# One-hot marks of a tally on VectorE: one comparison for eight tiles, or one for each tile from a scalar

## The edit

`mark` compares one tile at a time: `tensor_scalar` with the ramp (128x49, fp32) and one scalar per partition takes the place of `tensor_tensor` with both inputs broadcast to 128x8x49. The scalar is an fp32 copy of `high`, made by ScalarE for eight tiles at a time in four rotating buffers (`whole`). VectorE makes the marks of six tiles before its loop and then one in each turn, six tiles ahead of the target's one-hot; `highed` counts tiles where it counted groups, and TensorE waits for the tile's own mark.

```diff
--- before.py
+++ after.py
@@ -951,6 +951,8 @@
     SIGNS = 12
     LEAD = 8
     HIGHS = 3
+    WHOLES = 4
+    SOON = 6
     CAT = ACCW + 7
     SUMS = 2
     SLOTS = (1, 4)
@@ -999,6 +1001,7 @@
         digits = half[:, :].bitcast(I32).rearrange("p (n q) -> p n q", q=P)
         sign = [sb(f"k_sign{s}", [P, P], BF16) for s in range(SIGNS)]
         hot = [sb(f"k_hot{s}", [P, GROUP, NW], BF16) for s in range(HIGHS)]
+        whole = sb("k_whole", [P, WHOLES, GROUP])
         change = sb("d_change", [P, LOGD - LOGF, P])
         odd = sb("d_odd", [P, 2], I32)
         oddsign = sb("d_oddsign", [P, 1])
@@ -1031,6 +1034,7 @@
         product = ctx.enter_context(nc.psum_tensor("e1_product", [P, BANK], F32))
         signed = sem("k_signed")
         highed = sem("k_highed")
+        wholed = sem("k_wholed")
         tallied = sem("k_tallied")
         emptied = sem("k_emptied")
         flipped = sem("e1_flipped")
@@ -1159,8 +1163,17 @@
                         slot, side = slot + 1, 1 - side
                         yield
 
+            def whole_of(u):
+
+                wait_if(eng, highed, GROUP * (u - WHOLES + 1))
+                eng.activation(whole[:, u % WHOLES, :], b.high[:, GROUP * u:GROUP * (u + 1)], ACT.Copy).then_inc(wholed, 1)
+
             def sign_of(t):
 
+                if t == 0:
+                    whole_of(0)
+                if t % GROUP == 0 and t + GROUP < GT:
+                    whole_of(t // GROUP + 1)
                 wait_if(eng, tallied, t - SIGNS + 1)
                 eng.activation(sign[t % SIGNS][:, :], b.ramp[:, 0:P], ACT.Sign, bias=b.low[:, t:t + 1],
                                scale=1.0).then_inc(signed, 1)
@@ -1436,11 +1449,13 @@
                 if g < TALLIED:
                     eng.tensor_tensor(b.times[:, :], b.times[:, :], sums[g % SUMS][:, CAT:CAT + NW], ALU.add).then_inc(added, 1)
 
-            def mark(u):
-
-                wait_if(eng, tallied, GROUP * (u - HIGHS + 1))
-                eng.tensor_tensor(hot[u % HIGHS][:, :, :], b.ramp[:, 0:NW].unsqueeze(1).broadcast_to([P, GROUP, NW]),
-                                  b.high[:, GROUP * u:GROUP * (u + 1)].unsqueeze(2).broadcast_to([P, GROUP, NW]),
+            def mark(t):
+
+                u, q = t // GROUP, t % GROUP
+                wait_if(eng, tallied, t - HIGHS * GROUP + 1)
+                if q == 0:
+                    eng.wait_ge(wholed, u + 1)
+                eng.tensor_scalar(hot[u % HIGHS][:, q, :], b.ramp[:, 0:NW], whole[:, u % WHOLES, q:q + 1], None,
                                   ALU.is_equal).then_inc(highed, 1)
 
             def mark_group(g):
@@ -1502,13 +1517,14 @@
             summing = 0
             eng.memset(b.times[:, :], 0.0).then_inc(emptied, 1)
             eng.wait_ge(emptied, 1)
-            mark(0)
+            for t in range(SOON):
+                mark(t)
             for t in range(TILES):
                 wait_if(eng, summed, t - ONEHOTS + 1)
                 eng.tensor_scalar(onehot[t % ONEHOTS][:, :], b.ramp[:, 0:P], b.edst[:, EARLY + t:EARLY + t + 1], None,
                                   ALU.is_equal).then_inc(matched, 1)
-                if t % GROUP == 2 and t // GROUP + 1 < TALLIED:
-                    mark(t // GROUP + 1)
+                if t + SOON < GT:
+                    mark(t + SOON)
                 if t % GROUP == 4 and t // GROUP >= 1:
                     add(summing)
                     summing += 1
@@ -1600,7 +1616,7 @@
 
             def tally(t):
                 eng.wait_ge(signed, t + 1)
-                eng.wait_ge(highed, t // GROUP + 1)
+                eng.wait_ge(highed, t + 1)
                 eng.matmul(sums[t // GROUP % SUMS][:, CAT:CAT + NW], sign[t % SIGNS][:, :],
                            hot[t // GROUP % HIGHS][:, t % GROUP, :], start=False, stop=(t % GROUP == GROUP - 1),
                            skip_group_check=True).then_inc(tallied, 1)
```

## The computation

```python
hx = jnp.einsum('ni,rio->rno', x, weight)
msg = hx[edge_type, src]
agg = jax.ops.segment_sum(msg, dst, num_segments=num_nodes)   # 200000 edges, dst sorted, 6250 nodes, 8 relations
node_repr = agg * ALPHA ** 0.5 + h_bias + (x @ loop_weight) * (1.0 - ALPHA) ** 0.5

# attention over 131072 other edges; node numbers from 6250 on are left out
e = jax.nn.leaky_relu(a_src[src] + a_dst[dst], negative_slope=0.2)
denom = jax.ops.segment_sum(jnp.exp(e - e_max[dst]), dst, num_segments=M)
agg = jax.ops.segment_sum(h[src] * alpha[:, :, None], dst, num_segments=M)
```

## Where the time went without the edit

| | |
|---|---|
| profiled execution | 4285.15 us, span 4283.4 us, mean granted TensorE clock 0.918 |
| GpSimd gathers of the stage (L1199), x1040 | 1001.7 us busy, 316.9 us idle before them |
| stage, first gather to last addition | 608.0 to 1933.5 us |
| 607 to 800 us (193 us) | PE 138.25, DVE 138.48, ACT 79.72, GpSimd 146.39 us busy |
| 1000 to 1160 us (160 us) | PE 113.30, DVE 89.65, ACT 53.61, GpSimd 121.92 us busy |
| 1500 to 1700 us (200 us) | PE 168.70, DVE 83.78, ACT 62.32, GpSimd 151.95 us busy |
| tally matmuls (L1604), x1024 | median 188 ns |
| `sign` (L1165), x1024 | median 392 ns |

### Its profile

How to read it: one execution, slowest core, us unless ns; L and a number is a source line. 1 busy time by engine, 2 the same in 40 slices (tenths; PEclk the granted TensorE clock), 3 DMA queues, 4 the chain that set the end, 5 groups by cost and what they waited for, 6 DMA issues and landing times. The chain is left out here.

```text
span 4283.4 us, 74278 instructions
## 1 busy us (share of the span) xinstructions
PE 3654.7 (85%) x19739; PEld 2736.6 (64%) x19739; DVE 2717.2 (63%) x9603; ACT 1744.8 (41%) x4053; POOL 2802.9 (65%) x2913
## 2 busy tenths in 40 slices
PE   5999977777687889886899999968769999996988
PEld 2565544444455557645788888866358888885667
DVE  7866757666544444336455555568978888886862
ACT  4766644333233233324444544436523333333420
POOL 6777667777777777771777777751667767675330
PEclk9999997888899999865899999989879999998988
DMA  8665553333444443531433333346389999993001
GB/s 285 205 208 200 203 179 113 112 110 113 123 129 131 132 120 105 165 104 22 102 70 66 71 66 70 68 115 212 119 301 384 368 364 385 362 383 125 1 1 60
DMA packets 362257, 690.88 MB, mean 161 GB/s; under 512 B 70066, under 2 KB 188224, under 8 KB 355485
## 3 DMA queue, kind: packets, MB, share of 16 engines
q0 software_dynamic: 133184, 338.60, 26.8%
q1 hardware_dynamic: 228671, 347.51, 24.0%
HBM read 572.74 MB, written 113.14 MB: 160 GB/s over the span
## 5 line engine op out<-in xcount | busy, mean ns | idle before, releaser
L1199 POOL DMA_INDIRECT e_ring<-table,erow x1040 | 1001.7, 963 | 316.9 <-issue 172.2
L1650 PE MATMUL e_sums<-e_ring,e_onehot 128*128 128x257 f32 x2080 | 772.1, 476 | 297.0 <-DMA e_ring<-table,erow 250.8
L2749 POOL DMA_INDIRECT t_source<-source_rows,t_index x632 | 605.6, 958 | 206.6 <-issue 157.8
L1650 PEld LDWEIGHTS e_sums<-e_ring,e_onehot 128*128 128x128 f32 x2080 | 363.1, 216 | 528.2 <-issue 288.9
L1762 POOL DMA_INDIRECT e_ring<-table,esrc x544 | 532.4, 979 | 215.9 <-issue 124.7
L1165 ACT ACTIVATE k_sign<-ramp,low 128x128 bf16<-128x128 f32 x1024 | 361.3, 394 | 436.5 <-PE e_sums L1604 417.5
L1847 PE MATMUL e_total<-e_loads,e_times 128*128 128x256 f32 x3072 | 505.4, 301 | 21.1 <-DMA e_loads<-table 16.7
L645 POOL DMA_INDIRECT r_ring<-rows,esrc x400 | 381.2, 953 | 156.4 <-issue 77.8
L1745 ACT ACTIVATE e_times<-e_tally 128x320 fp32r<-128x320 f32 (+4 forms) x640 | 259.8, 426 | 491.4 <-PE e_tally L1831 486.5
L1847 PEld LDWEIGHTS e_total<-e_loads,e_times 128*128 128x128 f32 x3072 | 411.8, 191 | 70.1 <-issue 29.8
L2933 PE MATMUL t_raw<-big,t_w 128*128 128x256 f32 x1600 | 375.8, 389 | 19.2 <-ACT t_hidden L2768 18.6
(11 more groups left out here) (570 smaller groups left out, 6600.2 us busy)
## 6 DMA issues: line engine op xcount, KB each, us to landing
e_loads<-table SPq DMA_DIRECT2D x512, 256.0 KB
table<-stage SPq DMA_DIRECT2D x49, 1024.0 KB
outputs<-first_outputs SPq DMA_DIRECT2D x49, 512.0 KB, 6.5
first_outputs<-t_stage SPq DMA_DIRECT2D x96, 256.0 KB
t_near<-near_rows SPq DMA_DIRECT2D x79, 256.0 KB
e_ring<-table,erow POOLq DMA_INDIRECT x1040, 2.8
table<-n_split SPq DMA_DIRECT2D x49, 256.0 KB, 2.1
t_source<-source_rows,t_index POOLq DMA_INDIRECT x632, 2.5
```

What stands on the lines that cost most here:

```text
L1199: eng.indirect_dma_start(ring[:, t % RING, 0:D], None, table, bass.IndirectOffsetOnAxis(ap=b.erow[:, EARLY + t:EARLY + t + 1], axis=0)).th ...
L1650: eng.matmul(sums[g % SUMS][:, 0:ACCW], onehot[t % ONEHOTS][:, :], ring[:, t % RING, :], start=(t % GROUP == 0), stop=(t % GROUP == GROUP ...
L2749: eng.indirect_dma_start(source[s][:, q, :], None, a.source_rows, bass.IndirectOffsetOnAxis(ap=index[s][:, q:q + 1], axis=0)).then_inc(gat ...
```

## A guess before measuring

The prediction took GpSimd's gathers to bound the relation sums and added VectorE time to stay hidden. It added 2 us of gather lengthening to 4285.5 us, for about 4287 us, range 4279 to 4299 us.

## Measured

New time over old: 0.9973, so close to no change.

The changed kernel takes 4273.86 us (median of 9 runs, 4271.3 to 4282.26) against 4286.22 us for the kernel before (median of 9 runs). The ratio is 0.9973, with a 95% interval of 0.9963 to 0.9982: faster by 0.27%. The profiled execution took 4277.66 us, with a span of 4275.9 us and a mean granted TensorE clock of 0.919.

What follows compares the result with a forecast made beforehand.

Steps and rivals of the forecast that it cites:

- GpSimd's gathers set the pace of the stage: Relation sums: 1040 gathers, 1001.7 us busy plus 316.9 us idle, fill nearly all of 608 to 1932 us.
- The added VectorE time does not reach the end: Relation sums: narrow marks add 1.0 us per group, about 133 us on VectorE; waits and ring absorb it, gathers get nothing.
- The added tensor_scalar marks lengthen gathers by 2 to 3 us: Relation sums: small marks overlapping gathers stretch 1024 short ones, adding 2 to 3 us in all.
- The share behind that term: Gathers beside added marks: each of 1024 was assumed to cost a tenth to a fifth of the 17 ns excess.
- the removed wide comparison was priced at nothing for the gathers: VectorE's 128x392 comparison, 557 ns per eight tiles: its removal got no term for shorter gathers in the sum.
- the 17 ns between the gathers' mean and median: GpSimd gathers: mean 963 ns against median 946 ns, with some long gathers overlapping VectorE's tensor_scalar operations.
- the way to a faster kernel: Gathers in the relation sums: the wide comparison would have to stretch them; all their excess is 18 us; faster 0.11.

## Looking back

### Why the prediction was wrong

**GpSimd's gathers set the pace of the stage: right.** Their idle time stayed at 316.9 us, their waits for TensorE stayed at 0.3 us or less, and the stage became shorter by what the gathers' own durations lost, 1317.3 to 1310.3 us with 1001.7 to 994.6 us busy.

**The added VectorE time does not reach the end: right.** It was put at 133 us, with 200 ns for a mark. A mark takes 267 ns, so the marks took 200 us more (71.4 to 271.2) and that term was too small, but neighbouring operations overlap and VectorE's busy time rose by 106 us (2717.2 to 2823.2). Its waits for TensorE's sums from 607 to 1160 us fell from 125.4 to 79.5 us. With a further reduce of 549 ns for every eight tiles on top, the kernel still took 4277.91 us, a ratio of 0.9975 to the kernel before, where the change itself has 0.9973.

**The added tensor_scalar marks lengthen gathers by 2 to 3 us: right in size.** The 159 gathers that have a narrow mark running 0.13 us after their start lie 3.3 us in all over the 944 ns of an undisturbed one, 0.6 us of it in one gather that waited past the operation after the mark as well. The share behind that term, a tenth to a fifth of 17 ns, had no row under it, so the agreement is partly luck.

**What failed: the removed wide comparison was priced at nothing for the gathers.** The prediction put the 17 ns between the gathers' mean and median down to tensor_scalar operations, and let only the sum of the excess stand as a bound, 18 us, for the way to a faster kernel; it named that way, but its sum has no term for it. The chief single source of the excess was the wide tensor_tensor that the change takes away. In the kernel before, the 38 gathers that had it running 0.13 us after their start carry 8.8 of the 20 us of excess over 944 ns. The cause is that this comparison has both inputs in SBUF, and a gather that comes to its own reading waits until it ends: of these, the gathers over 1.05 us end a median of 0.82 us after the comparison's end. So the marks' net is 8.8 - 3.3 = 5.5 us less, of the 7.1 us by which the gathers' sum fell. The other 1.6 us stand beside the sort's and the other operations of VectorE, which carry 7.5 us of excess before and 5.8 us after; over all six profiles they carry 4.5 to 8.4 us, so this part may well be chance.

That this comparison is the cause, and not only a coincidence of the timeline, was shown by putting it back. With the comparison added to the changed kernel and overwritten by the narrow marks, the kernel took 4288.42 us, 1.0001 of the kernel before, and the gathers' sum was 1004.5 us. With a tensor_reduce of the same 128x392 elements and the same duration in its place, which has one SBUF input, it took 4277.91 us and the sum was 995.2 us. With the marks made wide again but still read from ScalarE's fp32 copies it took 4288.08 us, so the copies bring nothing. With the marks tile by tile but by tensor_tensor it took 4284.94 us, 0.9990 of the kernel before, so the hand-over by tiles brings little either. It is the second SBUF input that has to go: the reduce differs in opcode and output width too, but tensor_tensor operations of the sort with one input in PSUM do not lengthen gathers (100 gathers, 2 ns in the mean). That fewer inputs are harmless does not follow, as some tensor_scalar operations with one SBUF input hold a gather as well (13 of the 194 gathers beside a 128x128 one-hot in the kernel before end 0.82 us after it).

The Trainium skill, SBUF — State Buffer, section "Who interferes with whom", states that a VectorE instruction with two SBUF inputs contends with a GpSimd instruction that reads SBUF, and that one with at most one SBUF input outside the two-port modes does not; its section "Summary: rules for kernel authors" adds that the second of the two to issue is fully blocked until the first finishes. The traces agree: all 100 gathers that started more than 0.01 us after a wide comparison, and that it still ran beside at 0.13 us, waited, 0.06 to 0.40 us, and beside the reduce a gather was at most 0.05 us longer. In all of these the gather was the second.

**What stays open.** The timed gain is 0.27%, 7.7 to 15.9 us by its interval, and the profiled pair differs by 7.5 us, 7.1 of them in the gathers; the profiled execution of the changed kernel is itself 3.8 us slower than its median. One profile is one sample of how gathers and marks fall together: the three kernels that hold a wide comparison have sums of 1001.7, 1005.4 and 1004.5 us, mean 1003.9, and the two with narrow tensor_scalar marks and no two-input one 994.6 and 995.2 us, mean 994.9. These 9.0 us lie inside the interval; whether 2 or 3 us more come from elsewhere was not settled. Nor was it settled what exactly the gather reads at 0.13 us, or why some gathers on which a wide mark falls within 0.05 us of their start are not held (946 ns), or which tensor_scalar operations hold a gather and which do not.

### What to carry to other kernels

Where back-to-back gathers on GpSimd set a stage's time, VectorE's idle share says nothing about what its operations cost: look at the gathers' mean against their median, and lay the long ones against VectorE's timeline, operations with two SBUF inputs first. Replace a long tensor_tensor with both inputs in SBUF by tensor_scalar with a scalar per partition, and measure the gathers beside it: here they still lie 3.3 us over, where it was 8.8. It paid even at more than three times the VectorE time (71.4 to 271.2 us, for a gain of 0.27%). Do it before splitting it: the split two-input form gained 0.10%.

### What the runs showed of the hardware

- A gather of 128 rows takes 942 to 949 ns on GpSimd when undisturbed, with 0.30 us between two. Held by a VectorE operation with two SBUF inputs, it ends 0.82 us after that operation (medians 0.820 in the kernel before, 0.822 with marks wide again, 0.820 with the comparison added). That is the undisturbed 0.944 us less 0.12 us, so it goes on where it stood.
- Sort steps of VectorE with one input in PSUM and one in SBUF do not hold it: beside about 100 of them in the changed kernel the gathers lie 2 ns over 944 in the mean.
- A tensor_scalar operation with one SBUF input can hold a gather as well. In the kernel before, a gather beside one of 128x384 (bf16 from fp16) took 1.10 us and ended 0.82 us after it; 13 of the 194 gathers beside a 128x128 fp32 one-hot end 0.82 us after it. Most are not held: the mean over those 194 is 15 ns.
- A held gather can stay held through a second operation. With the narrow marks made by tensor_tensor, three gathers came to their reading during a mark, a sort operation by tensor_scalar started before that ended, and the gathers ended 0.81 us after the second one, 1.25 to 1.27 us in all. Such chains explain a part, not all, of why that kernel kept 1003.1 us of gathers.
- tensor_scalar marks of 128x49 last 267 ns each and tensor_tensor ones of the same shape 206 ns, yet the kernel with the longer ones is the faster.
